# An AdaLN block with attention-like mixer and table-weight FFN: reordering the hand-over from the first batch's attention to its FFN

## The edit

Four things, all around the end of the first batch's attention. Three quarters of the first two FFN row blocks are loaded as soon as blocks 0 to 2 are stored, into xa and into R[0] (called xb) instead of H; the last quarter is written there by `residual` itself. Index tiles 17 to 21 are converted by GpSimd and no longer by ScalarE. The six trailing sums and chunk 15 are laid between halves of the transposes, and the masks of chunks 15 and 16 between the steps of the inverse square root in `stats`. The statistics' small buffer is doubled (`ln_sb`), and ScalarE's two attention loops are unrolled.

```diff
-        ls = sb("ls", [P, 5, A], F32)
+        ln_sb = sb("ln_sb", [P, 2, 4, A], F32)
+        xb = R[0].rearrange("p (a n) -> p a n", a=A)
+        ACT_IDX = AHEAD * NB + 1
# SyncE
+            def load_early_rows():
+                sp.wait_ge(xt_ready, K * NB)
+                sp.wait_ge(x2_out, 16 * (NB - 1))
+                sp.dma_start(xa[:, 0:A - 1], x2_rows[0, 0][:, 0:A - 1]).then_inc(x_in, 16)
+                sp.dma_start(xb[:, 0:A - 1], x2_rows[0, 1][:, 0:A - 1]).then_inc(x_in_h, 16)
             def load_idx(w, par):
                 if isinstance(w, int) and w < SUMMED:
-                    reach(sp, idx16_ready, w - 1)
+                    if w - 1 <= ACT_IDX:
+                        reach(sp, idx16_ready, w - 1)
+                    else:
+                        sp.wait_ge(idx16_late, w - 1 - ACT_IDX)
...
+                if last:
+                    store_bias(1)
+                    load_early_rows()
                 for w in range(AHEAD * (q + 1), AHEAD * (q + 2) - last):
                     load_idx(w, w % 2)
...
+                        src, done = ((xa[:, A - 1], x2_out), (xb[:, A - 1], x2_next))[k] if k < 2 else \
+                            (R[q % 2][:, k * C:(k + 1) * C], x2_rest)
+                        sp.dma_start(x2_rows[0, k][:, q], src).then_inc(done, 16)
+            for w in range(AHEAD * (NB + 1) - 1, SUMMED):
+                load_idx(w, w % 2)
             sp.wait_ge(x2_out, 16 * NB)
-            load_x(x2_rows[0, 0], LN_B[0])
-            load_idx(AHEAD * (NB + 1) - 1, 1)
-            sp.wait_ge(x2_rest, 16 * (K - 1))
-            load_x(x2_rows[0, 1], LN_B[1], H)
# GpSimd
+            def half_idx(w, par):
+                reach(pool, onehot_ready, w - 1)
+                pool.wait_ge(idx_in[par], (w - par) * 16 + 32)
+                nc.gpsimd.tensor_scalar(idx16[par], idx_sum[par], shift[:], None, ALU.add).then_inc(idx16_late, 1)
+            w = AHEAD * NB
+            half_idx(w + 1, 1)
+            half_idx(w + 2, 0)
             split_lo(LN_B[0], h2[0][:, 0], h2[1][:, 0])
-            split_lo(LN_B[1], h2[0][:, 1], h2[1][:, 1])
+            half_idx(w + 3, 1)
+            half_idx(w + 4, 0)
+            split_lo(LN_B[1], h2[0][:, 1], h2[1][:, 1], (0,))
+            half_idx(w + 5, 1)
+            split_lo(LN_B[1], h2[0][:, 1], h2[1][:, 1], (1,))
# ScalarE
-            with act.Fori(0, NB - 1) as q:
+            for q in range(NB - 1):
                 attn_block(q, False)
...
             w = AHEAD * NB
-            half_idx(w + 3, 1)
-            summed_out(w, 0)
-            half_idx(w + 4, 0)
-            summed_out(w + 1, 1)
-            half_idx(w + 5, 1)
-            act.wait_ge(vec_ready, 2)
-            summed_out(w + 2, 0)
-            norm(LN_B[0])
-            affine(LN_B[0], CB, SB, 0, h2[0][:, 0], lambda: None)
-            norm(LN_B[1], H)
-            for h in range(2):
-                affine(LN_B[1], CB, SB, 0, h2[0][:, 1], lambda: None, halves=(h,))
-                summed_out(w + 3 + h, 1 - h)
-            summed_out(w + 5, 1)
+            act.wait_ge(x2_out, 16 * NB)
+            norm(LN_B[0])
+            summed_out(w - 1, 1)
+            act.wait_ge(vec_ready, 2)
+            affine(LN_B[0], CB, SB, 0, h2[0][:, 0], lambda: None, halves=(0,))
+            act.wait_ge(x2_next, 16)
+            norm(LN_B[1], xb)
+            summed_out(w, 0)
+            affine(LN_B[0], CB, SB, 0, h2[0][:, 0], lambda: None, halves=(1,))
+            summed_out(w + 1, 1)
+            affine(LN_B[1], CB, SB, 0, h2[0][:, 1], lambda: None, halves=(0,))
+            summed_out(w + 2, 0)
+            affine(LN_B[1], CB, SB, 0, h2[0][:, 1], lambda: None, halves=(1,))
+            for i in range(3, 6):
+                summed_out(w + i, i % 2)
# VectorE
-                residual(q, half)
                 if last:
-                    masks(w + 3, 1)
-                    masks(w + 4, 0)
+                    dve.wait_ge(xt_ready, K * NB)
+                    dve.wait_ge(x2_out, 16 * (NB - 1))
+                residual(q, half, (xa[:, A - 1], xb[:, A - 1]) if last else ())
...
-            masks(w + 1, 1)
-            masks(w + 2, 0)
-            stats(LN_B[0])
-            masks(w + 3, 1)
-            stats(LN_B[1], H)
-            masks(w + 4, 0)
-            masks(w + 5, 1)
+            dve.wait_ge(x2_ready, K * NB)
+            masks_free(w - 1)
+            stats(LN_B[0], xa, 1)
+            masks_free(w)
+            stats(LN_B[1], xb, 0)
+            for i in range(1, 6):
+                masks(w + i, i % 2)
# TensorE
-            for i in range(3):
+            sum_chunk(w - 1, 1)
+            transpose_x(LN_B[0], NB, halves=(0,))
+            sum_chunk(w, 0)
+            transpose_x(LN_B[0], NB, halves=(1,))
+            sum_chunk(w + 1, 1)
+            transpose_x(LN_B[1], NB, xb, halves=(0,))
+            sum_chunk(w + 2, 0)
+            transpose_x(LN_B[1], NB, xb, halves=(1,))
+            for i in range(3, 6):
                 sum_chunk(w + i, i % 2)
-            transpose_x(LN_B[0], NB)
-            sum_chunk(w + 3, 1)
-            transpose_x(LN_B[1], NB, H)
-            sum_chunk(w + 4, 0)
-            sum_chunk(w + 5, 1)
             pe.wait_ge(w_built, SUMMED)
```

More of the change, by code:

```diff
@@ L197, in build @@
         idx_in = [sem("idx_in0"), sem("idx_in1")]
-        x2_out = sem("x2_out"); x2_rest = sem("x2_rest"); y_out = [sem("y_out0"), sem("y_out1")]
+        x2_out = sem("x2_out"); x2_next = sem("x2_next"); x2_rest = sem("x2_rest"); y_out = [sem("y_out0"), sem("y_out1")]
         id_zero = sem("id_zero"); id_ready = sem("id_ready"); wq_all = sem("wq_all")
@@ L209, in build @@
         lut_split = sem("lut_split"); esel_ready = sem("esel_ready"); diag_ready = sem("diag_ready")
-        idx_used = sem("idx_used"); idx16_ready = sem("idx16_ready")
+        idx_used = sem("idx_used"); idx16_ready = sem("idx16_ready"); idx16_late = sem("idx16_late")
         onehot_ready = sem("onehot_ready"); w_sum = sem("w_sum")
@@ L234, in _, with load_x @@
         def _(sp):
-            def load_x(src, m, tile=xa):
-                reach(sp, xt_ready, K * m if tile is xa else 0)
-                sp.dma_start(tile[:], src).then_inc(x_in if tile is xa else x_in_h, 16)
+            def load_x(src, m):
+                reach(sp, xt_ready, K * m)
+                sp.dma_start(xa[:], src).then_inc(x_in, 16)
+            def load_early_rows():
[3 more added lines that the diff above has]
+                sp.dma_start(xb[:, 0:A - 1], x2_rows[0, 1][:, 0:A - 1]).then_inc(x_in_h, 16)
             def load_idx(w, par):
                 if isinstance(w, int) and w < SUMMED:
-                    reach(sp, idx16_ready, w - 1)
+                    if w - 1 <= ACT_IDX:
+                        reach(sp, idx16_ready, w - 1)
+                    else:
+                        sp.wait_ge(idx16_late, w - 1 - ACT_IDX)
                     for d in range(2):
@@ L300, in _ @@
                 last = q == NB - 1
+                if last:
+                    store_bias(1)
+                    load_early_rows()
                 for w in range(AHEAD * (q + 1), AHEAD * (q + 2) - last):
                     load_idx(w, w % 2)
-                if last:
-                    store_bias(1)
                 if not last:
@@ L310, in _ @@
                         sp.wait_ge(x2_ready, K * q + k + 1)
-                        sp.dma_start(x2_rows[0, k][:, q], R[q % 2][:, k * C:(k + 1) * C]) \
-                          .then_inc(x2_rest if k else x2_out, 16)
-            sp.wait_ge(x2_out, 16 * NB)
-            load_x(x2_rows[0, 0], LN_B[0])
-            load_idx(AHEAD * (NB + 1) - 1, 1)
-            sp.wait_ge(x2_rest, 16 * (K - 1))
-            load_x(x2_rows[0, 1], LN_B[1], H)
-            for w in range(AHEAD * (NB + 1), SUMMED):
-                load_idx(w, w % 2)
+                        src, done = ((xa[:, A - 1], x2_out), (xb[:, A - 1], x2_next))[k] if k < 2 else \
[3 more added lines that the diff above has]
+                load_idx(w, w % 2)
+            sp.wait_ge(x2_out, 16 * NB)
+            sp.wait_ge(x2_next, 16)
+            sp.wait_ge(x2_rest, 16 * (K - 2))
             sp.wait_ge(lo_ready, K * (LN_B[1] + 1))
+            sp.wait_ge(idx16_late, SUMMED - ACT_IDX)
             for w in (SUMMED, SUMMED + 1):
@@ L401, in _, with split_lo @@
             nc.gpsimd.partition_all_reduce(c_wqall, c_wqmax, P, RMAX).then_inc(wq_all, 1)
-            def split_lo(m, hi, lo):
-                for k in range(K):
+            def half_idx(w, par):
+                reach(pool, onehot_ready, w - 1)
+                pool.wait_ge(idx_in[par], (w - par) * 16 + 32)
+                nc.gpsimd.tensor_scalar(idx16[par], idx_sum[par], shift[:], None, ALU.add).then_inc(idx16_late, 1)
+            def split_lo(m, hi, lo, halves=(0, 1)):
+                for k in (2 * h + i for h in halves for i in range(2)):
                     pool.wait_ge(hi_ready, K * m + k + 1)
@@ L436, in _ @@
             add_bias_rows(NB - 1, 0)
+            w = AHEAD * NB
```

(69 more changed lines are left out.)

## The computation

```python
# x: (2, 2048, 512) f32
mod = (silu(c) @ wmod).reshape(2, 6, 1, -1)          # sa, ca, ga, sb, cb, gb
h = layernorm(x) * (1 + ca) + sa
H = tanh(relu(rope(h @ W_Q)) + hh_b)                 # W_Q: 512 x 512
out = group_norm_rows(H, 32 groups) * gn_w + gn_b
out = swapaxes(out, -2, -1).reshape(B, T, C)         # transposed, then read as rows
x = x + ga * out
h = layernorm(x) * (1 + cb) + sb
gate, up = h @ lut[gate_idx].T, h @ lut[up_idx].T    # 1376 x 512 indices into 16 values
x = x + gb * ((silu(gate) * up) @ lut[down_idx].T)
```

## Where the time went without the edit

| what | us |
|---|---|
| median of three runs | 1066.49 |
| profiled execution, its own time | 1066.71 |
| its span in the trace | 1064.9 |
| TensorE matmul busy | 962.3 (90%) |
| VectorE busy | 597.5 (56%) |
| ScalarE busy | 416.8 (39%) |
| GpSimd busy | 170.2 (16%) |
| TensorE matmul busy from 185 to 225 us, granted clock 0.96 | 37.49 of 40 |
| the same from 225 to 265 us, granted clock 0.79 | 26.53 of 40 |

### Its profile

The page is one execution under the profiler, slowest core; times in us unless marked ns, Lnnn a source line. Parts: engine busy times, 40 slices in busy tenths (PEclk is TensorE's granted clock), DMA queues, the critical chain, the costliest instruction groups (busy, mean ns, idle before and its releaser), DMA issues.

```text
span 1064.9 us, 13246 instructions
## 1 busy us (share of the span) xinstructions
PE 962.3 (90%) x4480; PEld 467.2 (44%) x4480; DVE 597.5 (56%) x1384; ACT 416.8 (39%) x626; POOL 170.2 (16%) x151
## 2 busy tenths in 40 slices
PE   5869569986888988999998989999999999999998
PEld 5534326434333433444444444444444444444443
DVE  5599995886588873333887876432222432222312
ACT  2365864458565642225543532331222422222200
POOL 3111202003466641112202200110000001000000
PEclk9989887988899999999999999999999999999999
DMA  8668363270101011234135114222000113000011
GB/s 291 218 172 217 74 182 71 68 238 1 38 22 30 20 56 73 79 109 119 34 124 145 35 57 147 81 79 89 0 0 0 51 40 109 0 0 0 1 40 40
DMA packets 33738, 83.91 MB, mean 79 GB/s; under 512 B 2976, under 2 KB 2976, under 8 KB 30368
## 3 DMA queue, kind: packets, MB, share of 16 engines
q1 hardware_dynamic: 32544, 75.00, 21.4%
q0 software_dynamic: 1152, 8.39, 4.2%
HBM read 64.50 MB, written 18.87 MB: 78 GB/s over the span
## 4 chain that ended last, share of the span: by engine, by line
PE 68%; DVE 16%; ACT 7%; issue 6%; DMA 2%; SPq 1%; POOL 1%; ACTq 0%; DVEq 0%
PE ps L1127 27%; PE ps L1161 22%; PE ps L1094 7%; PE ps L1116 4%; PE ps L1082 2%; DVE R L820 2%; PE ps L1139 2%; ACT w_all L532 2%; PE ps L1174 2%; DVE hid L798 1%; DMA w_all<-wmod_dram 1%; DVE hd L829 1%; ACT R L541 1%; PE ps L1106 1%; ACT h L480 1%
## 5 line engine op out<-in xcount | busy, mean ns | idle before, releaser
L1127 PE MATMUL ps<-h,w_all 128*128 128x512 f16 x1920 | 424.8, 383 | 19.1 <-DVE hd L829 16.4
L1127 PEld LDWEIGHTS ps<-h,w_all 128*128 (+1 forms) x1920 | 188.7, 99 | 252.6 <-issue 19.9
L1161 PE MATMUL ps<-w_all,hid 128*128 128x512 f16 x1056 | 231.2, 381 | 4.7 <-DVE w_all L1011 4.7
L1161 PEld LDWEIGHTS ps<-w_all,hid 128*128 128x128 f16 x1056 | 103.6, 98 | 129.6 <-DVE w_all L1011 5.2
L829 DVE SCALAR_TENSOR_TENSOR hd<-ps,col,sg 128x512 f32<-128x512 f32 x80 | 59.9, 749 | 149.3 <-ACT sg L502 149.3
L502 ACT ACTIVATE sg<-ps,col 128x512 f32<-128x512 f32 x80 | 54.6, 683 | 181.8 <-PE ps L1127 181.5
L854 DVE SCALAR_TENSOR_TENSOR hd<-ps,col,gbB 128x512 f32<-128x512 f32 x32 | 24.0, 751 | 148.4 <-PE ps L1161 148.2
L517 ACT ACTIVATE hid<-hd 128x512 f32 (+1 forms) x88 | 55.2, 630 | 113.4 <-DVE hd L829 100.2
L407 POOL TENSOR_TENSOR h<-h,h 128x512 f16<-128x512 f32 x32 | 37.2, 1183 | 389.5 <-ACT h L487 389.5
L1094 PE MATMUL ps<-WQ,work 128*128 128x512 f16 x384 | 89.1, 394 | 4.0 <-DVE col L944 3.1
L1116 PE MATMUL ps<-hid,w_all 128*128 128x512 f16 x352 | 87.8, 412 | 4.6 <-ACT w_all L532 4.6
(11 more groups left out here) (110 smaller groups left out, 833.8 us busy)
## 6 DMA issues: line engine op xcount, KB each, us to landing
R<-x_dram SPq DMA_DIRECT2D x16, 1024.0 KB, 6.6
xa<-x_dram SPq DMA_DIRECT2D x15, 1024.0 KB, 5.9
hid<-idx_dram SPq DMA_DIRECT2D x44, 256.0 KB, 6.9
R<-bias_dram POOLq DMA_DIRECT2D x8, 1024.0 KB, 8.1
out_dram<-R SPq DMA_DIRECT2D x32, 256.0 KB, 2.2
x_dram<-R SPq DMA_DIRECT2D x7, 1024.0 KB, 5.1
w_all<-wmod_dram SPq DMA_DIRECT2D x6, 1024.0 KB, 15.2
h<-idx_dram SPq DMA_DIRECT2D x11, 256.0 KB, 2.6
```

What stands on the lines that cost most here:

```text
L1127: ins = nc.tensor.matmul(bank(GU[2 * s + t]), W[wp][:, bass.ds(at, P)], h2[hp][:, s, k], start=(k == 0 and i == 0), stop=(k == K - 1 and i ...
L1161: ins = nc.tensor.matmul(bank(QY[par]), hid[hp][:, bass.ds(at, P)], W[wp][:, w_at:w_at + BLK], start=(j == 0 and i == 0), stop=(j == J - 1 ...
```

## Expected

Bound: a string of handovers, 54 us from last residual to first gate matmul. First norm near 221, ScalarE's 34 us to 255, 3 to 4 for conversions: FFN near 259, 9.5 us earlier; 1057 us, range 1051.5 to 1062.5.

## On the chip

Change in run time: -0.36%.

The changed kernel takes 1063.41 us (median of 20 runs, 1060.67 to 1067.18) against 1066.96 us (median of 20 runs of the kernel before): a ratio of 0.9964, with a 95% interval of 0.9953 to 0.9976. It is faster, by 3.55 us instead of the forecast 9.5.

A forecast was written before the change was run, and what follows sets the result against it.

The forecast's parts named there:

- forecast 9.5: Start of the FFN's matmuls: forecast near 259 us, 9.5 us earlier than the 268.68 of the kernel before.
- The statistics start at once and the first norm runs near 221 us instead of 241: After the last residual at 214.4 us: statistics interleaved with one chunk's masks take about 6.5 us, then the norm starts.
- The wait for an index tile on ScalarE: Before the FFN: ScalarE waits for an index tile landing 6.83 us after issue, its conversions ordered ahead of finished sums' copies.
- From there ScalarE is the fullest engine: From first norm to FFN: copies 16.6 us, affines 6.2, norms 5.9, casts some 5; 34 us, to 255.
- GpSimd's conversions only delay the last chunk by 3 to 4 us: End of the stretch: the last conversion, queued between GpSimd's subtractions, moves the FFN start from 255 to near 259.
- Both terms of the sum: FFN start: ScalarE's work to 255 us, plus 3 to 4 us of delay by GpSimd's last conversion.
- A conversion takes 2.5 us on GpSimd: Five index conversions moved to GpSimd: 2.5 us for 1024 elements, estimated from its 1264 ns for 512.
- the way to a slower kernel: GpSimd's conversions take twice 2.5 us and slow VectorE's masks; FFN start back at 268, time 1068 us; slower: chance 0.04.
- The FFN simply moves: Behind the stretch: the FFN is unchanged and only starts earlier.
- the forecast 259: Forecast FFN start in us: ScalarE's work to 255 plus 3 to 4 for the last conversion.

## Afterwards

### Why the prediction was wrong

It had the direction, and not the size: 1057 us was forecast, with a range up to 1062.5, and 1063.41 was measured. Below, "the stretch" is the time from the sum of chunk 14, the last weight sum inside the first batch's attention, to the first gate matmul of the FFN: 55.31 us in the kernel before and 52.44 in the changed one.

- *The statistics start at once and the first norm runs near 221 us instead of 241.* It ran at 222.55. The wait for an index tile on ScalarE, 5.7 us before, is gone as well. This part held.
- *From there ScalarE is the fullest engine, with work to 255 us, and GpSimd's conversions only delay the last chunk by 3 to 4 us, so the FFN starts near 259.* This step failed: the FFN started at 266.13. ScalarE's work was near the forecast (32.1 us busy from the first norm on, 34 forecast), but after the copies of chunk 14's sum it still stood idle for 9.2 us in front of later copies, where it had been 0.6 in the kernel before. What set the start of the FFN was the chain of conversion, masks and sums of the last three chunks. Both terms of the sum were too small. With conversions of 16 columns the FFN would start at 259.7 us (the 46.03 us of that run's stretch laid on the changed kernel's 213.69), and not at 255; and whole conversions add 6.4 us to that, and not 3 to 4.
- *A conversion takes 2.5 us on GpSimd.* It took 2.84 to 3.31, mean 3.0. The sum counted neither what that adds when each conversion stands in line with subtractions, nor what GpSimd's running does to VectorE: the 56 masks of the stretch took 30.1 us instead of 23.3. The prediction named this clash only as the way to a slower kernel; it came, and ate most of the gain.
- *The FFN simply moves.* It did: its first group's gate and up matmuls took 140.09 us instead of 140.31, and the rest 655.4 instead of 655.9.

**The main cause of the small gain is the running time of the five conversions on GpSimd, in the chain themselves and through the masks that they slow.** With the order kept and the conversions cut to 16 of 1024 columns (so that most of the masks is made of old numbers) the stretch fell from 52.44 to 46.03 us, 9.3 less than in the kernel before instead of 2.9. It splits into 2.5 us by which the last three chunks' masks begin earlier, 3.3 by which they are shorter, and 0.5 behind them. The time fell to 1057.25 us. That this is nearly the forecast is luck: the forecast 259 already held 3 to 4 us for the conversions, which this kernel has almost rid itself of.

The strongest rival was the order of GpSimd's work. With the conversion of tile 19 moved ahead of two subtractions, and nothing else changed, it started 5.4 us earlier, but the stretch became only 2.2 us shorter (50.24 us), for the masks then ran without a pause and took 33.6 us. With short conversions the order made no difference (45.90 against 46.03 us). Order is thus a part of the price only because the conversions are long.

The same runs divide the 6.4 us. With the changed order no mask waits for a conversion, whether it is long or short; taking that wait away gave the 2.2 us. What is left between long and short conversions in that order, 4.3 us (50.24 to 45.90), comes with masks of 33.6 us against 24.7. So by these runs about two thirds of the price are paid through VectorE. Not all of it is the conversions' own doing: where ScalarE converted and GpSimd did the same five instructions for nothing, the masks also took 33.6 us, against 23.8 without them, and of these 9.8 us 5.9 are masks beside the five instructions, while the rest are masks that now ran into subtractions. There the stretch grew by only 0.6 us, as VectorE had had 10.6 us of idle time; so what slowed masks cost depends on whether VectorE has room.

With the conversions back on ScalarE, each laid as early as its masks allow, the kernel took 1059.28 us: the other parts of the change are worth 7.7 us against the kernel before, and moving the conversions to GpSimd gave 4.1 of them away (1063.41 less 1059.28, medians of runs at different times). In the stretch alone it is 6.4 us, of which 3.6 are given away.

A part of the differences between medians lies outside the stretch: the profiled executions reach the sum of chunk 14 between 210.4 and 213.7 us though the variants of the changed kernel are alike up to there, and the first FFN group's gate and up matmuls take 139.2 to 143.0 us, the longer ones at a granted clock of 0.92 or 0.93 instead of 0.95. Why a given kernel gets the one or the other was not tried, and one and the same kernel, with GpSimd's idle work, gave both 1057.6 and 1063.9 us. So the stretch, and not the medians, carries the argument.

### What to carry to other kernels

Price work moved to an idle engine by the chain that waits for it, at that engine's own duration for that very form, and by what its running does to its neighbours: here ScalarE's 1.15 us became 3.0 us for each of five conversions, and VectorE's masks became 6.8 us longer. Before giving GpSimd anything, look in the trace for a VectorE group with two durations, one alone and one beside GpSimd: the kernel before already had eight masks in 2.77 us alone and in 4.70 us beside subtractions. An engine that looks fullest by its sum of work is not the limit while its pieces wait for a chain through three others, as ScalarE's copies did here.

### What the runs showed of the hardware

Eight masks of 128x1024 half-precision numbers take VectorE 2.77 us alone, 0.346 each; a single one shows 0.41, as they overlap. During one conversion of 3.31 us on GpSimd, where 9.6 would fit, only five began: three of the usual length and two of 1.25 us. The slowing is mutual: the conversion takes 2.84 or 2.86 us where no mask runs beside it, and 2.95 to 3.31 where masks run throughout.

The six masks that overlap that conversion, in the run with the changed order (count: shortest, median and longest in ns, first and last start; the first began ahead of the conversion):

```profile
L835 DVE TENSOR_SCALAR hid<-hid x6: 412/413/1253, 233.6 to 236.1; 128x1024 f16<-128x1024 f16 x6
```

Beside a subtraction it goes otherwise. Six subtractions of the changed kernel ran beside masks, 1.31 to 1.33 us each, and each time one mask lasted 1.36 to 1.38 us and ended 0.28 us after the subtraction. The masks and the subtractions of one such pair:

```profile
L834 DVE TENSOR_SCALAR hid<-hid x2: 1368/1369/1370, 253.8 to 255.1; 128x1024 f16<-128x1024 f16 x2
```

```profile
L427 POOL TENSOR_TENSOR h<-h,h x2: 1315/1322/1330, 253.6 to 254.9; 128x512 f16<-128x512 f32 x2
```

In the timeline of the kernel before, the two paces of eight masks:

```profile
232.68 2.77 DVE L798 TENSOR_SCALAR hid<-hid 128x1024 f16<-128x1024 f16 x8
...
252.00 4.71 DVE L798 TENSOR_SCALAR hid<-hid 128x1024 f16<-128x1024 f16 x8 [0.56 <-PE ps L1116]
```

The Trainium skill's page "SBUF — State Buffer", section "Who interferes with whom", says that VectorE's two-port modes, which a tensor-scalar operation can enter, share a port pair with GpSimd, and that the later of two such instructions is blocked for the whole of the other. That they hinder each other, the traces bear out (23.8 us of masks became 33.6). For the subtractions the blocking fits too: the held-up masks ended 0.28 us after them. For the conversions it does not: the longest mask beside one, 1.26 us, is less than half of the shortest conversion, 2.84, and three of five masks ran at their usual 0.41.
